# One 512-column matmul over both halves of z in the context product, with the second accumulator weighed by ScalarE and added to x by GpSimd

### What is the reference?

```python
B, N, E, FF, L = (8, 1024, 256, 128, 2)
x, mask = node_fts, rel_edges == 0
for k in range(L):
    q = einsum('bnd,fd->bnf', x, Wq[k]) + bq[k]
    kk = einsum('bnd,fd->bnf', x, Wk[k]) + bk[k]
    scores = where(mask, -1e10, einsum('bof,bif->boi', q, kk) / sqrt(FF))
    attn = where(mask, 0.0, softmax(scores, axis=2))
    ctx = einsum('boi,bid->bod', attn, x)
    ctx = einsum('bnd,ed->bne', ctx, Wc[k])
    x = layer_norm(x + ctx, ln_g[k], ln_b[k])
```

### Which lines change?

For all tiles but the last eight of the run, a context chunk is two matmuls: the high part of the probabilities by both halves of z, 512 columns, into the whole bank, and the low part by the high half of z, 256 columns, into the bank's first half. ScalarE copies the second half, times the row's weight, to SBUF; GpSimd adds x to it; VectorE's y takes that sum where it took x. The instructions added sit in ScalarE's step after the high part of the probabilities, and in GpSimd's norm of the tile before, between its third and fourth operation.

```diff
@@ TensorE, context of tile u
                         high, low = halvesT[u % RING][:, i, :], halvesT[u % RING][:, TILES + i, :]
+                        if in_two(last, u):
+                            nc.tensor.matmul(ctx_ps[u % 2][:, :].rearrange("p (a d) -> p a d", a=2), high, zz[:, i, :, :],
+                                             start=i == 0, stop=i == TILES - 1)
+                            done = nc.tensor.matmul(ps, low, zz[:, i, 0, :], start=False, stop=i == TILES - 1,
+                                                    skip_group_check=True)
+                            continue
                         nc.tensor.matmul(ps, high, zz[:, i, 0, :], start=i == 0, stop=False)
                         nc.tensor.matmul(ps, high, zz[:, i, 1, :], start=False, stop=False)
                         done = nc.tensor.matmul(ps, low, zz[:, i, 0, :], start=False, stop=i == TILES - 1)
@@ ScalarE, step g, after the high part of the probabilities
+                u = g - LAG
+                if exists(p, last, u) and in_two(last, u):
+                    r = u % 2
+                    act.wait_ge(ctx_made, p * STEPS + (u + 1))
+                    act.wait_ge(weighted, (p * STEPS + u) // 2 + 1)
+                    if p * STEPS + u >= 2:
+                        act.wait_ge(x_by_lows_made, p * STEPS + u - 1)
+                    nc.scalar.activation(by_lows[:, r, :], ctx_ps[r][:, D:2 * D], ACT.Identity,
+                                         scale=weight[:, u % RING:u % RING + 1]).then_inc(by_lows_made, 1)
@@ GpSimd
+            def add_x(n):
+                if n < TWO_LAST:
+                    p, u = (n // STEPS, n % STEPS)
+                    r = u % 2
+                    pool.wait_ge(by_lows_made, n + 1)
+                    if n >= 2:
+                        pool.wait_ge(y_made, n - 1)
+                    nc.gpsimd.tensor_tensor(x_by_lows[:, r, :], by_lows[:, r, :],
+                                            nodes[node_set(p, u // TILES)][:, u % TILES, :],
+                                            ALU.add).then_inc(x_by_lows_made, 1)
@@ GpSimd, norm(p, u)
                 nc.gpsimd.tensor_tensor(centred[:, :], y[:, r, :], moments[:, r, 0:1].to_broadcast([P, D]),
                                         ALU.subtract).then_inc(norm_step, 1)
+                add_x(p * STEPS + u + 1)
@@ VectorE, y of tile u
+                    if in_two(last, u):
+                        dve.wait_ge(x_by_lows_made, p * STEPS + (u + 1))
...
                                                    scalar=weight[:, r:r + 1],
-                                                   in1=nodes[node_set(p, u // TILES)][:, u % TILES, :],
+                                                   in1=x_by_lows[:, u % 2, :] if in_two(last, u) else
+                                                   nodes[node_set(p, u // TILES)][:, u % TILES, :],
```

More of the change, by code:

```diff
@@ L185, in gnn_kernel @@
         y = sb("y", [P, RING, D])
+        by_lows = sb("by_lows", [P, 2, D])
+        x_by_lows = sb("x_by_lows", [P, 2, D])
         stats = sb("stats", [P, RING, 6])
@@ L248, in gnn_kernel @@
         y_made = sem("y_made")
+        by_lows_made = sem("by_lows_made")
+        x_by_lows_made = sem("x_by_lows_made")
         stats_made = sem("stats_made")
@@ L449, in probs_of, with in_two @@
             return late_probs if last and g > STEPS - TILES and g % 2 else probs_ps[:, :]
+        def in_two(last, u):
+            return not (last and u >= STEPS - TILES)
+        TWO_LAST = (PAIRS - 1) * STEPS + STEPS - TILES
         def late_bank(h):
@@ L649, in norm @@
                                         ALU.add).then_inc(nodes_made, 1)
+            add_x(0)
             for p in range(PAIRS - 1):
```

### Where does the old version spend its time?

The page is one execution under the profiler, slowest core; times in us unless marked ns, Lnnn a source line. Parts: engine busy times, 40 slices in busy tenths (PEclk is TensorE's granted clock), DMA queues, the critical chain, the costliest instruction groups (busy, mean ns, idle before and its releaser), DMA issues.

```text
span 698.3 us, 14774 instructions
## 1 busy us (share of the span) xinstructions
PE 686.6 (98%) x5113; PEld 504.1 (72%) x5113; DVE 628.7 (90%) x1298; ACT 511.8 (73%) x836; POOL 488.4 (70%) x808
## 2 busy tenths in 40 slices
PE   8899999999999999999999999999999999999996
PEld 7576767777776777767777776777767777776775
DVE  5999988999898998999999998899989999888897
ACT  4887788677777788777777778877687777777661
POOL 3986766676776666667767667667767667667686
PEclk9999999999999999999999999999999999999999
DMA  9787889889999879889989888998898975566564
GB/s 330 240 209 166 189 215 195 204 168 209 226 197 234 182 172 239 179 176 222 221 202 225 184 186 207 204 190 204 189 224 205 214 181 122 121 144 129 107 151 122
DMA packets 351298, 134.15 MB, mean 192 GB/s; under 512 B 325492, under 2 KB 342904, under 8 KB 351224
## 3 DMA queue, kind: packets, MB, share of 16 engines
q1 hardware_dynamic: 349936, 131.63, 83.7%
q10 hardware_dynamic: 1128, 1.05, 0.5%
q0 software_dynamic: 160, 0.52, 0.2%
HBM read 43.52 MB, written 8.39 MB: 74 GB/s over the span
## 4 chain that ended last, share of the span: by engine, by line
PE 94%; DVE 3%; issue 1%; DMA 1%; ACT 1%; POOL 0%; POOLq 0%; DVEq 0%; ACTq 0%
PE proj_ps L1106 23%; PE ctx_ps L1234 16%; PE ctx_ps L1236 16%; PE ctx_ps L1235 16%; PE scores_ps L1205 8%; PE scores_ps L1203 8%; PE scores_ps L1202 8%; DMA landing<-halves 1%; PE ctx_ps L1106 1%; DVE halves L986 1%; PE scores_ps L1251 0%; DVE masked_scores L977 0%; PE proj_ps L1147 0%; DVE peaks L852 0%; DVE z L847 0%
## 5 line engine op out<-in xcount | busy, mean ns | idle before, releaser
L1234 PE MATMUL ctx_ps<-z,landing 128*128 128x256 f16 x1024 | 279.1, 273 | 1.0 <-DVE y L1013 0.8
L1235 PE MATMUL ctx_ps<-z,landing 128*128 128x256 f16 x1024 | 279.1, 273 | 0.0
L1236 PE MATMUL ctx_ps<-z,landing 128*128 128x256 f16 x1024 | 279.1, 273 | 0.0
L977 DVE CUSTOM_DVE_ANT_0 masked_scores<-scores_ps,penalty 128x1024 f32<-128x1024 f32 x128 | 156.1, 1219 | 29.5 <-PE scores_ps L1205 28.5
L761 ACT ACTIVATE probs_ps<-masked_scores,exp_bias,minus_scale 128x1024 f32<-128x1024 f32 x124 | 149.9, 1209 | 4.1
L986 DVE SCALAR_TENSOR_TENSOR halves<-probs_ps,halves 128x1024 f16<-128x1024 f32 x124 | 151.2, 1219 | 0.0
L634 POOL TENSOR_TENSOR var_eps<-moments,eps 128x1 f32<-128x1 f32 x124 | 28.4, 229 | 150.7 <-DVE moments L1035 150.7
L779 ACT ACTIVATE halves<-probs_ps 128x1024 f16<-128x1024 f32 x124 | 125.7, 1014 | 2.1
L1234 PEld LDWEIGHTS ctx_ps<-z,landing 128*128 128x128 f16 x1024 | 100.2, 98 | 19.8 <-DVE y L1013 1.1
L1235 PEld LDWEIGHTS ctx_ps<-z,landing 128*128 128x128 f16 x1024 | 100.2, 98 | 17.9
L1236 PEld LDWEIGHTS ctx_ps<-z,landing 128*128 128x128 f16 x1024 | 100.2, 98 | 11.7
(11 more groups left out here) (142 smaller groups left out, 1049.3 us busy)
## 6 DMA issues: line engine op xcount, KB each, us to landing
adj_in<-in_adj SPq DMA_DIRECT2D x56, 512.0 KB, 4.6
nodes<-in_x SPq DMA_DIRECT2D x32, 256.0 KB, 3.3
out<-nodes SPq DMA_DIRECT2D x31, 256.0 KB, 2.8
nodes<-in_adj SPq DMA_DIRECT2D x8, 512.0 KB, 7.3
landing<-halves SPq DMA_TRANSPOSE x127, 3.8
xT<-x_halves SPq DMA_TRANSPOSE x56, 3.7
landing<-in_L_gnn_Wc ACTq DMA_DIRECT2D x2, 256.0 KB, 7.9
landing<-in_L_gnn_Wq ACTq DMA_DIRECT2D x2, 128.0 KB, 5.7
```

Source lines behind the costliest of these rows:

```text
L977: nc.vector.tensor_tensor_reduce(out=masked_scores[:, :], in0=scores_ps[:, :], in1=penalty[s % 2][:, t, :], scale=-1.0 / SCALE, scalar=3e3 ...
L1234: nc.tensor.matmul(ps, high, zz[:, i, 0, :], start=i == 0, stop=False)
L1235: nc.tensor.matmul(ps, high, zz[:, i, 1, :], start=False, stop=False)
L1236: done = nc.tensor.matmul(ps, low, zz[:, i, 0, :], start=False, stop=i == TILES - 1)
```

### How long did it take before?

| | before |
|---|---|
| time, median of three runs | 700.58 us (700.47 to 700.59) |
| profiled execution | 700.4 us, its span 698.3 us |
| TensorE busy (granted clock 0.999) | 686.6 us, 98% |
| VectorE busy | 628.7 us, 90% |
| ScalarE busy | 511.8 us, 73% |
| GpSimd busy | 488.4 us, 70% |
| GpSimd idle ahead of the first operation of a norm (L634), 124 norms | 150.7 us, for VectorE's moments |
| TensorE idle ahead of context matmuls (L1234) | 1.0 us |
| VectorE idle ahead of masked scores (L977), 128 times | 29.5 us, 28.5 of it for TensorE's scores |

### What did the forecast say?

TensorE was taken to bound the kernel, with 94% of the chain that ended last its own work. Only the matmuls' fixed part, an estimated 2.3 us, was saved and the additions cost nothing, giving 698.3 us, range 696.6 to 700.7.

### What happened to the run time?

Change in run time: +0.58%.

The kernel takes 704.6 us, the median of five runs (704.06 to 705.24), where the kernel before took 700.58 us beside it: a ratio of 1.0058, 95% interval 1.0045 to 1.0072. It is 4.0 us slower; 698.3 us was forecast.

The account below looks back on a forecast made before the run.

Parts of the forecast that it names:

- TensorE's saving is 1.6 to 3.2 us: TensorE's context chunks: one matmul of three goes, saving only its fixed part, 1.7 to 3.3 ns in each of 960 chunks.
- what is added lies beside the path if it keeps its slots: ScalarE's copy made by about 352.2, GpSimd's addition ending near 353.5, 1.5 us before VectorE's y; GpSimd idles 1.2 us per norm.
- nothing draws on VectorE's small slack: VectorE, 90% busy with about 0.2 us per step to spare; the 2.3 us estimate charged nothing against it.
- The way named to the other side, 704 us: ScalarE or GpSimd late, VectorE waits for the addition, masked scores late: 0.05 us lost per step; slower by over 0.2%: 0.14.

### Why was the prediction wrong?

**The main cause.** The kernel became 4.0 us slower because GpSimd's added 0.73 us operation per tile fell over VectorE's operations that GpSimd can hold up, and ScalarE's added copy then hit a VectorE with hardly any slack left. VectorE's weight operation (a product of two 128x2 tiles) took 360 ns on average instead of 169 ns; 41 of its 64 instances ended just after a GpSimd operation that was running when they began, against 4 before. With the same 1298 instructions VectorE's busy time rose from 628.7 to 650.3 us, its wait for TensorE's scores fell from 28.5 to 5.7 us, and the chain of work that ended last goes 34% through VectorE and 22% through TensorE, which had 94%. Either part taken away takes the loss away. With the addition cut to 2 of 256 columns, every other part of the change kept, the kernel took 697.75 us instead of 704.6 us. Without ScalarE's copy it took 701.18 us, beside 700.51 us of the kernel before. With both kept and only VectorE's weight made by a reduction, which is not held, it took 700.18 us, VectorE 12.3 us less busy. How much of the rest has_edge (128x2), the penalty (128x1024) and x_halves (128x512) cost, which also grew, stays open.

**That TensorE's saving is 1.6 to 3.2 us: right.** The forecast took only the fixed part of a matmul as saved, some 2.3 us. The kernel before with the 512-column matmuls alone took 698.42 us, 2.1 us less. The Trainium skill, TensorE: Matmul & The Clock Gate, section "Wait — 56ns, not 53.3ns?", has a fixed cost of about 2.5 ns per matmul at the high clock; 2.1 us over the 960 chunks is 2.2 ns for each matmul dropped, which agrees.

**That what is added lies beside the path if it keeps its slots: wrong, and this step decided the sign.** The slots themselves were read well enough: the addition takes 0.73 us (0.75 forecast), the copy 0.46 us, ScalarE 78% busy (81% forecast), and VectorE's wait for the addition was 2.1 us, once, in the whole run. But a slot was judged only by whether its result comes in time and whether its own engine is free. That GpSimd's being busy makes VectorE's operations longer was left out. GpSimd's idle 1.2 us per norm was not free time: it was the stretch in which VectorE ran most of its penalties (46 of 56 met no GpSimd operation, 27 of 56 after) and weights (56 of 64, 20 after), and nearly half of its has_edge operations (29 of 64, 1 after). The trace of the kernel before already hinted at it: its 64 equal has_edge operations took from 205 to 725 ns, and 30 of them were held. The copy was taken to lie beside the path too; with the addition in place it cost 3.4 us.

**That nothing draws on VectorE's small slack: wrong.** The forecast gave VectorE about 0.2 us per step to spare and put nothing in its sum that would use it. In the kernel before, VectorE waited 28.5 us for TensorE's scores, 0.22 us per tile, so the slack was read rightly; the charge was the error. The holds added 21.6 us to VectorE's busy time over the run. Alone they nearly fit: the kernel before with GpSimd's addition and nothing else took 700.89 us against 700.51 us. With TensorE 2.1 us quicker by the matmuls alone VectorE's wait for scores was only 25.7 us, and more of the holds showed: the change without ScalarE's copy took 701.18 us, 2.8 us above the matmuls alone. ScalarE's copy then brought 3.4 us more. That this is not by GpSimd's wait for the copy was shown by taking that wait away, which left 704.75 us. The waits point to the high parts of q and k, which ScalarE makes after the copy: VectorE waited 7.7 us for them in that run and 2.7 us without the copy. The costs do not add: with the addition narrow, the same copy cost nothing (697.75 us).

**The way named to the other side, 704 us: the time was near, the mechanism only in part.** It had VectorE waiting for a late addition, which did not happen. It also had ScalarE running late in dense steps, and its late high parts did count once VectorE had little slack. That the sum came out near 704.6 us is luck: it was made of 0.05 us lost in each of 120 steps, a figure that was assumed and not read from a trace.

### What carries over to other kernels?

Before giving GpSimd more work, look at what VectorE does in GpSimd's idle stretches: if operations of VectorE that GpSimd can hold up fall there (here tensor-scalar operations and a product of two SBUF tiles), that idle time is in use, and even a 128x2 operation can be stretched from 0.15 to 0.5 us. The minimum and maximum of one group of equal instructions show it in the profile of before. And when several engines are near their limits, a cost that is nothing alone (the copy, the addition) is no evidence for the pair.

### What did the runs show of the hardware?

A product of two 128x2 tiles on VectorE had a median of 148 ns before and of 486 ns after, by nothing but the moment at which it met GpSimd. Reciprocals of the same size stayed at 147 to 159 ns, and batch-norm statistics of 256 columns at 411 to 430 ns. Writing has_edge with a stride of two elements did not free it: 410 ns on average against 420 ns. Holding goes the other way too: GpSimd's one-column addition (var_eps), 227 ns on average with the narrow addition, took 292 ns in the change. It took over 0.3 us 28 times of 124 there, 10 times in the kernel before, and each time it ended 0.04 to 0.06 us after VectorE's x_halves, which had begun before it.
